# Message pass of a graph layer: routing of a batch cut into eight parts, low one-hots moved to the head of VectorE's step, zero product ahead of the weighted sums removed

## What was changed

`route_choice` is cut into three parts and `route_slots` into five. For the first five batches (`paced`) the parts stand in eight consecutive steps: choice in steps 28 (two parts) and 29, `rank` in 30, slots in 31 to 35 for the first batch, and the sends start in step 35 and not 31. The last three batches keep the old steps. The two copies per tile into `hrow` become two copies per run of tiles (`runs_of`), and `send` waits for the run. In VectorE's step `lows(k+2)` goes ahead of `alphas(k+1)`, and `weights(k+1)` right behind it, ahead of `places(k)`. The product of zeros goes; the first round of the weighted sums already has `start=True` in each of the four column groups.

```diff
-        LAST_STEP = HALVES + 10 + 2 * SIZES[-1]
+        SENT_PACED, SENT_LAST = 14, 10
+        CHOICE_PARTS, SLOT_PARTS = 3, 5
...
+            first = [2 * STARTS[b + 1] + SIZES[b] + (SENT_PACED if paced(b) else SENT_LAST) for b in range(BATCHES)]
+            return [STARTS[b] + k - first[b] for b in range(BATCHES) if 0 <= k - first[b] < SIZES[b]]
+        def paced(b):
+            return b < BATCHES - 3
+        def routed(k, offset, compact):
+            return [b for b in range(BATCHES) if 2 * STARTS[b + 1] + SIZES[b] + (offset if paced(b) else compact) == k]
+        def runs_of(b):
+            cut = (STARTS[b] // HR + 1) * HR
+            return [(STARTS[b], min(cut, STARTS[b + 1])), (cut, STARTS[b + 1])] if cut < STARTS[b + 1] else [(STARTS[b], STARTS[b + 1])]
...
                     def send(t):
-                        wait(g, s_rows_done, 2 * t + 2)
+                        wait(g, s_rows_done, 2 * runs_to(t))
...
-                        pe.matmul(psum[:, SUM_BANK[h], 0:D], zeros[:, 0:P], zeros[:, 0:D], start=True, stop=True)
...
-                        for b in tiled(k, 8):
+                        for b in routed(k, 9, 8):
                             rank(b)
...
+                            for first, last in runs_of(b):
+                                ring = slice(first % HR, first % HR + last - first)
+                                cols = slice(first - STARTS[b], last - STARTS[b])
+                                wait(v, s_h, last)
+                                v.tensor_copy(hrow[:, ring, D].bitcast(I32), token_b[:, cols]).then_inc(s_rows_done, 1)
+                                v.tensor_copy(hrow[:, ring, D + 1], gate_b[:, cols]).then_inc(s_rows_done, 1)
...
+                        if k + 2 < HALVES:
+                            lows(k + 2)
                         if k + 1 < HALVES:
                             alphas(k + 1)
-                        if k + 2 < HALVES:
-                            lows(k + 2)
+                            weights(k + 1)
                         if k < HALVES:
                             places(k)
-                        if k + 1 < HALVES:
-                            weights(k + 1)
...
-                        for b in tiled(k, 10):
-                            route_slots(b)
+                        for part in range(SLOT_PARTS):
+                            for b in routed(k, 10 + part, 10):
+                                route_slots(b, part)
...
-                        for b in tiled(k, 8):
-                            route_choice(b)
+                        for part in range(CHOICE_PARTS):
+                            for b in routed(k, 7 + part // 2, 8):
+                                route_choice(b, part)
```

More of the change, by code:

```diff
@@ L1463, in sent_at, with runs_to @@
         def sent_at(k):
-            return [STARTS[b] + k - 10 - SIZES[b] - 2 * STARTS[b + 1] for b in range(BATCHES) if 0 <= k - 10 - SIZES[b] - 2 * STARTS[b + 1] < SIZES[b]]
+            first = [2 * STARTS[b + 1] + SIZES[b] + (SENT_PACED if paced(b) else SENT_LAST) for b in range(BATCHES)]
[7 more added lines that the diff above has]
+            return [(STARTS[b], min(cut, STARTS[b + 1])), (cut, STARTS[b + 1])] if cut < STARTS[b + 1] else [(STARTS[b], STARTS[b + 1])]
+        def runs_to(t):
+            return sum(first <= t for b in range(BATCHES) for first, _ in runs_of(b))
         def batch_logits(b):
@@ L2093, in route_logits, with route_choice @@
                         v.tensor_tensor(logits_n, logits_n, wide(red_n), ALU.subtract).then_inc(s_r, 1)
-                    def route_choice(b):
+                    def route_choice(b, part):
                         n = SIZES[b]
                         expos_n, chosen_n, tmp_n, red_n, prob_n, expert_n = expos[:, 0:n, :], chosen[:, 0:n, :], tmp[:, 0:n, :], red[:, 0:n], prob[:, 0:n], expert[:, 0:n]
[L2098 to L2109, removed]
-                        else:
-                            dve.done(v.tensor_copy(seen, new_seen))
-                            v.tensor_tensor(chosen_n, wide(expert_n), ids(n), ALU.is_equal).then_inc(s_r, 1)
@@ L2114, in route_slots @@
-                    def route_slots(b):
+                        if part == 0:
+                            wait(v, s_re, b + 1)
+                            dve.then(v.tensor_reduce(red_n, expos_n, AX.X, ALU.add))
+                            dve.then(v.reciprocal(red_n, red_n))
+                            dve.done(v.tensor_tensor(expos_n, expos_n, wide(red_n), ALU.mult))
+                        elif part == 1:
+                            dve.wait()
+                            dve.then(v.tensor_reduce(prob_n, expos_n, AX.X, ALU.max))
+                            dve.then(v.tensor_tensor(tmp_n, expos_n, wide(prob_n), ALU.not_equal))
+                            dve.done(v.scalar_tensor_tensor(out=tmp_n, in0=tmp_n, scalar=float(NE), in1=ids(n), op0=ALU.mult, op1=ALU.add))
+                        else:
+                            dve.wait()
+                            dve.then(v.tensor_reduce(expert_n, tmp_n, AX.X, ALU.min))
+                            if b == 0:
+                                dve.then(v.tensor_tensor(chosen_n, wide(expert_n), ids(n), ALU.is_equal))
+                                dve.done(v.memset(seen, 0.0))
+                                v.tensor_scalar(chosen[:, 0, :], chosen[:, 0, :], valid, None, ALU.mult).then_inc(s_r, 1)
+                            else:
+                                dve.done(v.tensor_copy(seen, new_seen))
+                                v.tensor_tensor(chosen_n, wide(expert_n), ids(n), ALU.is_equal).then_inc(s_r, 1)
@@ L2115, in route_slots @@
+                    def route_slots(b, part):
                         n = SIZES[b]
                         chosen_n, tmp_n, prob_n, expert_n, pos_n, kept_n, trash_n, token_n, gate_n = chosen[:, 0:n, :], tmp[:, 0:n, :], prob[:, 0:n], expert[:, 0:n], pos[:, 0:n], kept_b[:, 0:n], trash_b[:, 0:n], token_b[:, 0:n], gate_b[:, 0:n]
-                        wait(v, s_rm, b + 1)
-                        dve.wait()
-                        v.tensor_tensor(tmp_n, batch_places(b).rearrange("p (t e) -> p t e", e=NE), chosen_n, ALU.mult).then_inc(s_lgc, 1)
@@ L2120, in route_slots @@
[L2120 to L2125, removed]
```

46 lines of the change are left out of this document (30 added, 16 removed).

## The program it belongs to

```python
xn = layernorm(x)
e = (leaky(proj_s[src] + proj_t[dst]) @ W_attn.T)[:, 0]
alpha = exp(e - m[src]) / segment_sum(exp(e - m[src]), src)[src]
agg = segment_sum(xn[src] * alpha[:, None], dst)          # the message pass
x = x + agg @ W_fc.T + b_fc + mixer(xn)
h = layernorm(x).reshape(T, D)                            # from here: routing
idx = argmax(softmax(h @ gate_w + gate_b)); prb = its probability
pos = running count of earlier tokens with the same expert; kept = pos < C
buf[idx, pos] = h                                         # then the expert products on buf
```

## Where the time went without the edit

| what | value |
|---|---|
| time, three executions | 2179.74, 2184.84 (median), 2191.25 us |
| span of the profiled execution | 2181.3 us, 44890 instructions |
| busy over the span | PE 1899.4 (87%), DVE 1486.4 (68%), ACT 781.6 (36%), POOL 1223.5 (56%) |
| message pass, first fetch to last weighted sum | about 1201 to 1714 us |
| expert products | about 1757 to 2181 us |

### One profiled run, no edit

The page is one execution under the profiler, slowest core; times in us unless marked ns, Lnnn a source line. Parts: engine busy times, 40 slices in busy tenths (PEclk is TensorE's granted clock), DMA queues, the critical chain, the costliest instruction groups (busy, mean ns, idle before and its releaser), DMA issues. The chain is left out here.

```text
span 2181.3 us, 44890 instructions
## 1 busy us (share of the span) xinstructions
PE 1899.4 (87%) x12055; PEld 1346.6 (62%) x12055; DVE 1486.4 (68%) x6582; ACT 781.6 (36%) x3785; POOL 1223.5 (56%) x1251
## 2 busy tenths in 40 slices
PE   8997888878888888888887899999999679999997
PEld 5654555545555545555544566666666479999996
DVE  7775788878887888788787587666767624343433
ACT  6772444444444444444443011111111123333332
POOL 0006777777777777777774576656766312222222
PEclk9997889889888899899898799889999789999998
DMA  7867888888888888888885898877978566565650
GB/s 238 245 220 208 254 243 253 248 242 242 254 245 241 251 247 250 241 253 250 246 253 165 249 313 264 266 234 254 323 245 259 157 242 200 195 202 191 204 186 28
DMA packets 287974, 507.17 MB, mean 233 GB/s; under 512 B 59024, under 2 KB 199730, under 8 KB 287580
## 3 DMA queue, kind: packets, MB, share of 16 engines
q1 hardware_dynamic: 212556, 279.91, 40.8%
q0 software_dynamic: 75152, 224.23, 34.3%
HBM read 394.78 MB, written 112.83 MB: 233 GB/s over the span
## 5 line engine op out<-in xcount | busy, mean ns | idle before, releaser
L836 POOL DMA_INDIRECT pool_mem<-node_tab,edges x592 | 580.9, 981 | 346.1 <-issue 339.7
L1659 POOL DMA_INDIRECT main<-node_tab,edges x294 | 287.6, 978 | 189.2 <-issue 81.6
L967 PE MATMUL psum<-main 32*128 32x258 f32 x1568 | 217.3, 468 | 76.9 <-DVE main L1088 73.6
L977 PE MATMUL psum<-pool_mem,ident 128*128 128x258 f32 x592 | 201.0, 469 | 34.4 <-DMA pool_mem<-node_tab,edges 34.3
L876 ACT ACTIVATE main<-score_all,neg_max 128x8 f32<-128x8 f32 x98 | 29.6, 302 | 555.0 <-DVE neg_max L1119 555.0
L836 POOL DMA_INDIRECT main<-node_tab,edges x192 | 189.5, 987 | 58.5 <-issue 54.2
L2655 POOL DMA_INDIRECT out_dram<-pool_mem x56 | 56.9, 1016 | 282.3 <-DVE pool_mem L2752 266.6
L2685 PEld LDWEIGHTS psum<-pool_mem,main 128*128 128x128 f32 x1792 | 210.9, 194 | 3.3 <-issue 0.5
L2685 PE MATMUL psum<-pool_mem,main 128*128 128x128 f32 x1792 | 211.3, 277 | 0.1
L1000 PE MATMUL psum<-wkvT,main 128*128 128x512 f32 x392 | 200.6, 637 | 7.8 <-ACT main L886 7.5
L882 ACT ACTIVATE main<-main 128x64 f32<-128x64 f32 x784 | 197.9, 334 | 24.1 <-DVE main L1133 23.6
(11 more groups left out here) (284 smaller groups left out, 3656.8 us busy)
## 6 DMA issues: line engine op xcount, KB each, us to landing
main<-in_L_ffn_w_dram SPq DMA_DIRECT2D x64, 1024.0 KB, 5.4
main<-kept_rows SPq DMA_DIRECT2D x98, 640.0 KB
kept_rows<-pool_mem SPq DMA_DIRECT2D x74, 640.0 KB, 5.5
kept_rows<-main SPq DMA_DIRECT2D x24, 640.0 KB
node_tab<-pool_mem SPq DMA_DIRECT2D x49, 258.0 KB, 3.0
main<-proj_t SPq DMA_DIRECT2D x392, 32.2 KB
pool_mem<-node_tab,edges POOLq DMA_INDIRECT x592
moe_in<-zeros SPq DMA_DIRECT2D x32, 258.0 KB, 3.8
```

What stands on the lines that cost most here:

```text
L836: g.indirect_dma_start(source_rows(r, u, ZW + D), None, node_tab, bass.IndirectOffsetOnAxis(ap=edges[:, 0, HALF * k + u:HALF * k + u + 1], ...
L967: mm = pe.matmul(psum[:, Z_BANK[q], 0:ZW], hot_T[h][rows_q, j * P:(j + 1) * P], t_win[rows_q, h, :], start=True, stop=(pair in BY_VECTOR), ...
L977: pe.matmul(psum[:, Z_BANK[u % GROUPS_W], 0:ZW], ident[:, :], source_rows(r, u, ZW), start=False, stop=True).then_inc(s_z, 1)
L1659: g.indirect_dma_start(rows_g[k % R3][:, u - KEEP, 0:n], None, node_tab, bass.IndirectOffsetOnAxis(ap=edges[:, 0, HALF * k + u:HALF * k + ...
```

## On the chip

The edit saved 2.4% of the run time.

The changed kernel takes 2130.86 us (median of four runs, 2125.07 to 2138.78), the kernel before 2183.86 us on the same chip. The ratio is 0.9757, with a 95% interval from 0.9726 to 0.9787: 53 us faster, where 38 were forecast. The profiled execution took 2134.03 us, with a span of 2132.2. Its median there was between 2184 and 2193 us, so kernels are compared by their ratios and not by their times; a ratio given in us is taken of 2184.

The account below looks back on a forecast made before the run. TensorE was taken to bound steps 5 to 27, several queues later, GpSimd's queue after the change. Stretch gains of 41.9 us less 4 gave 38: span 2181.3 to 2143.3, plus 3.5 to the median, 2147 us; range 2122 to 2173.

Parts of the forecast that it names:

- 17 to 27: Message-pass steps with a tile's turn and logits: 11 x 4.25 = 46.8 us, gain 4.3, DMA floor 4.18 a step.
- 28 to 33: Message-pass steps at 4.6 us each: 27.6 us against 35.0, gain 7.4.
- 34 to 89: Four message-pass batches, seven routing steps at 4.6 us plus 34.6 for send steps: 267.2 against 293.6, gain 26.4.
- taken off for coupling: 4 us off the summed 41.9, as VectorE, GpSimd and DMA engines are near the bound and meet through a ring.
- The zero product: TensorE's queue, steps 5 to 97: removing it frees 49.4 us, with a gain between nothing and 49.4.
- a rival of small chance: TensorE without its filler falls to the lower clock so often that it decides everywhere: 2211 us; chance 0.06.
- The order in VectorE's step: Low one-hots first: bounds -1 to 19.7 us of TensorE's wait, set at nothing of its own, inside the step times.
- The routing: VectorE's routing spread over steps: little work saved, its concentration goes; 4.24 us a step of work, 4.6 taken.
- GpSimd's queue as the bound: Message pass after the change: 3.83 us a step, 5.15 with a send; gain at most 66 us if it never waits.
- The DMA floor: Steps 5 to 27: DMA engines need 3.79 us a step in the first stretch, 4.18 in the second.
- The clock rival: Message pass: TensorE's gaps lower the clock to 0.85 and late gathers add; gain only 14, 2169 us; chance 0.20.
- Signs of right and wrong: Message-pass trace: right if step 44 is below 6 us, stage about 425; wrong if clock under 0.90, among others.

Follow-up runs that it names:

- e8: The changed kernel with the choice's parts all in one step and the roots cut 4 and 8, not 6 and 6; ratio 0.9761.
- e1: The kernel before without the product of zeros, keeping routing in lumps and the old order in VectorE's step; ratio 1.0032.

## Afterwards

### Why the prediction was right, and where it was not

The forecast of 2147 us was 16 us too high; the range held the time. Of the 16, 11 are in the spans (2143.3 forecast, 2132.2), and 5 are the way from span to median, which was 3.5 us up for the kernel before and 1.3 us down for this one. The 11, step by step:

| stretch | forecast | measured |
|---|---|---|
| 5 to 16 | 46.8 | 46.0 |
| 17 to 27 | 46.8 | 47.2 |
| 28 to 33 | 27.6 | 25.8 |
| 34 to 89 | 267.2 | 263.6 |
| 90 to 97 | 36.1 | 36.0 |
| taken off for coupling | 4 | 0 |
| start, tail | 0 | 1.4 earlier, 0 |

- **The zero product**: right in size (49.4 us of queue, 49.7 of work gone). Right that it isn't gained in full. Not foreseen that alone it would lose: the prediction put its gain "below nothing only through the clock" and left that to a rival of small chance; that is where it went, with the longer waits for the one-hots.
- **The order in VectorE's step**, "nothing of its own": the step that failed. It is worth 11 us alone (0.9949) and some 12 on top of the other two (0.9757 against 0.9814), within the bounds of -1 and 19.7. What the bounds were made of was right, the value chosen was not. Alone it takes 6.6 us of TensorE's idle time and 8.8 of half-clock time, 4.4 of them lost; the waits for the look-up were on the path, and the prediction counted them inside its step times without a term for them.
- **The routing**: right that the concentration is what costs; alone it gives 28 us (0.9873), the largest of the three. Right that the counts no longer wait for the choice, except in the last batches, which keep the old steps. Wrong that the step then has room: the roots and the last part of the choice share a step, and the one-hot behind them is late by up to 2.7 us.
- **GpSimd's queue as the bound**: half right. Its wait for the sums fell to 32.0 us, as foreseen (under 35). That a load on it costs more than before isn't shown. The send phases are the stretch where it leads: by the sums, steps 39 to 45 take 41.0 us and the same seven of the next three batches 36.7, 37.5 and 35.3, the last three near the 36.1 of its queue; the other seven take 27.3 to 30.7, where 32.2 was forecast. Two errors offset each other in steps 34 to 89: the sends took 12 us more than forecast, the rest 16 less. That the whole stretch came out within 4 us is luck in good part.
- **The DMA floor** of steps 5 to 27: not a floor. The forecast for steps 17 to 27 (46.8) is near the 47.2 measured, but because TensorE's own work there is 45.2 us, the prediction's 4.11 a step; e8 took 44.9, under the DMA engines' 46.0.
- **The clock rival**: the stage's granted clock is 0.93, not 0.85, and this kernel stays out of it because the other two edits shorten the waits. The rival's mechanism is real: in e1 the zero product alone is gone, the stage has 0.86, and it came out slower. (By its own gain of 14 the rival's time would be some 2170, not 2169.) "Less 4 for coupling" has no counterpart in the traces.
- **Signs of right and wrong**: step 44 is below 6 us as foreseen, but its jolt stands in step 45. The median step is 4.2 us, the stage 418.6 us where about 425 was said.

The Trainium skill (TensorE: Matmul & The Clock Gate, What's actually happening) has the throttled clock as the default state, which activity releases. The runs agree: 133 us of the lower clock without the product, 73 with it moved ahead of the look-up, 54 with it in its old place.

What stays open is how the gain of all three, 21 us over the sum, divides between the clock and the idle time: the account shows less given back to both when the waits are shorter, but it rests on one execution of each kernel, and no run held the clock fixed.

### What to carry to other kernels

Work on an engine that is 94% busy isn't worth its time if the engine then waits for the next thing: before such work is removed, look at who feeds the step behind it, and remove the waits first. Split a stage's time into work, idle time and what the lower clock costs; an edit that moves only the first may be paid back by the others, and edits should be tried together as well as alone. A busy share of 0.9 on the DMA engines, or on a queue, is a suspicion and not a bound; adding or taking away a load there prices it, if the trace shows that the load came about: here four memsets a step hid in issue time, and fewer bytes left the packets as many.

### What the runs showed of the hardware

- A product that computes nothing held TensorE's clock up: its removal alone took the time at the lower level from 54 to 133 us of some 470, and a look-up behind a gap of 2.25 us took 2.37 us, where it takes 1.21 to 1.32 at the full clock. The lower level doesn't come with each gap: behind 1.85 us in e8 the look-up took 1.32.
- The DMA engines' share hardly follows the bytes: 9% fewer GB/s, in as many packets, gave 0.88 in place of 0.90.
- Four memsets of 128x1 in a row on GpSimd, 126 ns each in the records, overlap and take 0.20 us together; ahead of a gather they add 0.05 us to a queue that waits for nothing, since the issue gap of the gather falls from 0.30 to 0.15 us.
